# Cross stage of a three-stage decoder: the values product in three pieces over a ring of exponentials, the projections in the values banks, and the two halves merged ahead of the output product

## The chip, the cores and the metric

The kernel runs on one core of a Trainium2 chip. The metric is the device time of one execution in microseconds (us), lower is better. The number quoted is the median of three executions of the kernel before. The profile is of one further execution of the same program.

## The reference, cut to what matters

The input `x` is 16 sequences of 128 rows and 512 columns, float32. Three layers follow one another, each on a layer norm of the running `x`, each added to it:

1. a causal attention with 16 heads and one shared key/value head;
2. the cross stage, on 16 sequences of 128 channels by 512 positions. The change is here alone;
3. a gated feed-forward layer with quantised weights and rows.

```python
x = jnp.transpose(mask, (0, 2, 1))              # mask: the normed rows, 128 channels x 512 positions
qkv = x @ w_in.T + b_in                         # 3 x 128 columns
scores = einsum('bqhd,bkhd->bhqk', q, k) / sqrt(16)      # 8 heads of 16
scores = where(abs(i - j) <= 64, scores, -huge)          # a band
attn = softmax(scores);  o = einsum('bhqk,bkhd->bqhd', attn, v)
o = o @ w_out.T + b_out
y = relu(o.T) * ctx
out = einsum('nit,io->not', y, w_ct) + b_ct
```

## The kernel before, in words

`program` runs the three stages one after the other. `cross` handles one sequence `b` in a software pipeline of *steps*. Each engine has a program of its own, written out by hand: a loop over steps `b = -3 .. 17`, and in each step eight *slots* `s = 0 .. 7`. An instruction in the text runs in the order of the text on its engine, and waits on semaphores. Nothing else sets the order. `real(b)` leaves out sequences that do not exist. Note that `wait(eng, signal, n)` is in numbers of increments, so `wait(pe, v_ready, b + 2)` in step `b` waits for the values of sequence `b + 1`.

A slot stands for half a pair of heads. In slot `s` of step `b` the kernel handles two score units:

- the *maximum unit* of sequence `b + 1`: TensorE writes masks and scores into `Sm` (two PSUM banks, L754 and L762), and VectorE takes the maxima over them (L1008) before the next unit may write `Sm`;
- the *shifted unit* of sequence `b`: the same scores, less the maxima, into `Se` (two banks); ScalarE writes their exponentials to `ex` (L855) before the next unit may write `Se`.

Around these lie, once a step:

- **Projections.** `project` (L787) gives q and then k of sequence `b + 3` into the one bank `Ab`, in slots 5 and 7. Each result is split into three bfloat16 parts: `high` (ScalarE, L866), `rest` (VectorE, L998), `middle` (ScalarE, L870), `low` (GpSimd, L926). The parts of one result go to DRAM (`keep`, L953), and come back in another layout (`spread`, L960) as the tiles `Q` and `K` that step `b + 2` (for the maxima) needs.
- **Values.** The product with `wv` (L814, `Ab`), four copies into `Vw` (L1025, `head_values`), and the values product (`values`, L798): 128 small float32 matmuls of the exponentials of sequence `b - 1` into the two banks `XY`, all in slot 0. Half of the rows of `XY` are the product, the other half, by columns of ones in `Vw`, the sums of the exponentials.
- **Division.** ScalarE copies `XY` to `oU` (L882). VectorE brings the sums beside the products (`stream_shuffle`, L1048, one instruction over both halves), ScalarE takes Ln and Exp(-Ln) (L887, L889), and GpSimd multiplies (L941).
- **Output.** The output product (L838, two matmuls, one for each half `hh` of `oU`, into bank `Bb`), ReLU to `gate` (L901), the multiplication with `ctx` (L936), the product with `wct` (L825, bank `Ab`), and the addition to `X` (L1054).
- **Maxima.** Twice a step the maxima are transposed into `Bb` (`maxima_turned`, L782 and L783), split into three parts (L861, L1015, L920, L922) and sent by three small DMAs into three extra rows of `Q` (`maxima_rows`, L968). The shifted units of slots 0 and 4 wait for these.

Bank `Ab` is passed on by waits in the order v product, `wct` product, q projection, k projection. `ex` holds the four pairs of one sequence, so the exponentials of slot 0 wait for the whole values product (`pv_full`). In the last steps ScalarE also sums the feed-forward weights (L910).

The functions that the diff touches:

Of the kernel before, what the change touches and what calls it, by code (L numbers as in the profile page):

```python
# [13 lines left out]
P = 128  # L14
# [605 lines left out]


# [10 lines left out]
def setup_cross(nc, t, dram):  # L632

    with ExitStack() as ctx:
# [7 lines left out]
        names = ("wqk", "bqk", "wv", "bv", "wout", "bout", "wct", "bct")  # L642
# [8 lines left out]
        def _(sp):  # L651
            for name in names:
                dst = t[name][:, :, :] if name == "wout" else t[name][:, :]
                sp.dma_start(dst, dram[name]).then_inc(w_in, 16)
# [5 lines left out]
        @block.tensor  # L660
        def _(pe):
            pe.wait_ge(w_in, 16 * len(names))
            for hh in range(2):
                mm = pe.matmul(bv_out[:, 0:1], t["wout"][:, hh, :], t["bv"][:, hh:hh + 1], start=(hh == 0), stop=(hh == 1))
            mm.then_inc(folded, 1)
# [22 lines left out]
def cross(nc, t, dram):  # L688

    with ExitStack() as ctx:  # L690
# [12 lines left out]
        x1 = [sb(f"x1{i}", [P, D], F32) for i in range(3)]  # L703
# [5 lines left out]
        ex = sb("ex", [P, PAIRS, NT * WIN], F32)  # L709
        oU, rl = sb("oU", [P, 2, D], F32), sb("rl", [P, 2, D], F32)  # L710
        gate = sb("gate", [P, D], F32)
# [14 lines left out]
        ln_ready, rl_ready, oN_ready = sem("ln_ready"), sem("rl_ready"), sem("oN_ready")  # L726
# [17 lines left out]
        def _(pe):  # L744
# [40 lines left out]
            def project(b, at):  # L785
                wait(pe, x1_ready, b + 1)
                return pe.matmul(Ab[:, :], t["wqk"][:, at:at + P], x1[b % 3][:, :], start=True, stop=True)  # L787

            def values(b):
                wait(pe, ex_ready, SLOTS * (b + 1))  # L790
                wait(pe, v_ready, b + 1)
                wait(pe, o_ready, b)
                for tile in range(NT):
                    lo, hi = window(tile)
                    at = tile * WIN + lo - (tile - 1) * TS
                    for p in range(PAIRS):
                        for hh in range(2):
                            mm = pe.matmul(XY[32 * p:32 * p + 32, hh, lo:hi], Vw[b % 2][TS * hh:TS * hh + TS, tile, 32 * p:32 * p + 32],  # L798
                                           ex[TS * hh:TS * hh + TS, p, at:at + hi - lo],
                                           start=(tile == 0), stop=True, skip_group_check=True)  # L800
                mm.then_inc(pv_full, 1)

            def step(b):
                for s in range(SLOTS):
                    if real(b + 1):
                        maximum_scores(b + 1, s)
                    if s == 0:
                        if real(b):
                            wait(pe, gate_ready, b - 1)
                            maxima_turned(b, 1)  # L810
                        if real(b + 1):
                            wait(pe, k_rest, min(b + 3, B))
                            for c in range(KD):
                                mm = pe.matmul(Ab[:, c * P:(c + 1) * P], x1[(b + 1) % 3][:, c * P:(c + 1) * P], t["wv"][:, :],  # L814
                                               start=True, stop=True)
                            mm.then_inc(v_full, 1)
                        if real(b - 1):
                            values(b - 1)
# [7 lines left out]
                    if s == 4 and real(b + 1):  # L826
                        wait(pe, m_rest, 2 * (b + 1))
                        maxima_turned(b + 1, 0)
                    if s == 5 and real(b + 3):
                        wait(pe, k_rest, b + 3)  # L830
                        wait(pe, v_ready, b + 2)
                        wait(pe, x_new, b - 1)
                        project(b + 3, 0).then_inc(q_full, 1)
                    if s == 6 and real(b - 1):
                        wait(pe, m_rest, min(2 * (b + 1) + 1, 2 * B))
                        wait(pe, oN_ready, b)
                        for hh in range(2):
                            mm = pe.matmul(Bb[:, :], t["wout"][:, hh, :], oU[:, hh, :], start=(hh == 0), stop=(hh == 1))  # L838
                        mm.then_inc(out_full, 1)
                    if s == 7 and real(b + 3):  # L840
                        wait(pe, q_rest, b + 4)
# [804 lines left out]
```

## Time and profile before

| | us |
|---|---|
| median of 3 executions | 1332.1 (1330.04 to 1337.46) |
| the profiled execution, its own time | 1340.43 |
| its span in the profile | 1338.6 |
| mean granted TensorE clock over it | 0.936 of full speed |
| cross stage, from its first instruction after the attention stage to the last row written | 662 to 1109 |
| of it, steps 1 to 14 | 742.83 to 1065.46 |

Busy over the span: TensorE 81%, VectorE 67%, ScalarE 42%, GpSimd 37%. Positions are microseconds from the start of the span. A step is taken here from the start of its first maximum unit to the start of the next step's. The tables by stretch give, for each engine, busy time and number of instructions, then the granted TensorE clock (1.00 is 2.4 GHz, 0.50 is 1.2 GHz), the busy share of the DMA engines, and GB/s.

### The profile page before, as it was taken

What the parts mean: (1) busy time and instruction counts of PE and PEld (TensorE: products, weight loads), DVE (VectorE), ACT (ScalarE), POOL (GpSimd) and SP (SyncE); (2) the same over time, 40 slices, a digit from 0 to 9 for tenths busy, and PEclk for the clock granted to TensorE, in tenths of its full rate; (3) what the DMA queues carried; (4) which work ended last, traced back from release to release, by engine and by line L of the source; (5) the groups of instructions that cost most, each with busy time, mean ns of one, the idle gap of its engine ahead of it and who ended that gap; (6) DMA issues with size and microseconds to landing.
All of it is one profiled execution on the core that took longest, in us unless ns stands there. A gap on an engine that the chain in (4) does not pass through costs nothing. (4 is left out here: it accounts for less than half of the span.)

```text
span 1338.6 us, 24817 instructions
## 1 busy us (share of the span) xinstructions
PE 1084.5 (81%) x9368; PEld 740.6 (55%) x9384; DVE 897.1 (67%) x1677; ACT 557.6 (42%) x871; POOL 495.7 (37%) x445
## 2 busy tenths in 40 slices
PE   0799999999999999999627888798888750777775
PEld 0667776767767777775205666566566520333332
DVE  5687777777777777787345565555556437798884
ACT  3133333333333333333112565554555465355554
POOL 3243434343443434343111233233333123466653
PEclk9999999999999999999856999899999965799998
DMA  8200000000000000000174555464746103000000
GB/s 311 89 0 1 1 1 1 1 1 0 0 0 1 0 0 0 0 0 1 29 245 109 121 127 114 96 143 83 146 96 132 31 14 116 9 22 17 24 25 32
DMA packets 35502, 71.60 MB, mean 53 GB/s; under 512 B 8400, under 2 KB 21200, under 8 KB 31312
## 3 DMA queue, kind: packets, MB, share of 16 engines
q1 hardware_dynamic: 32384, 61.89, 18.9%
q10 hardware_dynamic: 2208, 4.59, 0.9%
q0 software_dynamic: 816, 3.87, 0.8%
q8 instruction: 59, 0.97, 0.3%
q14 instruction: 35, 0.29, 0.1%
HBM read 53.15 MB, written 16.78 MB: 52 GB/s over the span
## 5 line engine op out<-in xcount | busy, mean ns | idle before, releaser
L382 PE MATMUL Yb<-Wo,a_oN 128*128 128x512 f32 x512 | 232.7, 598 | 0.0
L1008 DVE TENSOR_REDUCE mx<-Sm 128x4 f32<-128x768 f32 x128 | 122.3, 955 | 94.2 <-PE Sm L762 93.6
L382 PEld LDWEIGHTS Yb<-Wo,a_oN 128*128 128x128 f32 x512 | 97.7, 192 | 99.4 <-issue 94.1
L468 POOL TENSOR_TENSOR a_ql<-a_rot,a_qh 128x512 fp32r<-128x512 f32 x64 | 83.6, 1311 | 182.0 <-ACT a_qh L437 182.0
L315 PE MATMUL Qb<-a_xTh,WqH 128*128 128x256 f32 x512 | 146.3, 286 | 2.4 <-DVE a_vl L569 2.4
L316 PE MATMUL Qb<-a_xTl,WqH 128*128 128x256 f32 x512 | 145.6, 284 | 0.0
L317 PE MATMUL Qb<-a_xTh,WqL 128*128 128x256 f32 x512 | 145.4, 284 | 0.0
L429 ACT ACTIVATE Lb<-Lb 128x512 f32<-128x512 f32 x64 | 37.2, 582 | 253.8 <-PE Ob L374 253.8
L855 ACT ACTIVATE x_ex<-Se 128x768 f32<-128x768 f32 x128 | 103.4, 808 | 77.0 <-PE Se L762 76.8
L475 POOL TENSOR_TENSOR a_pl<-a_pr,a_ph 128x512 fp32r<-128x512 f32 x64 | 83.5, 1305 | 115.1 <-ACT a_ph L424 115.1
L315 PEld LDWEIGHTS Qb<-a_xTh,WqH 128*128 128x128 f32 x512 | 99.0, 193 | 6.3 <-DVE a_vl L569 3.8
L531 DVE TRANSPOSE_TENSOR_REDUCE a_rmax<-Sb 128x16 f32<-128x512 f32 x64 | 45.9, 717 | 83.5 <-PE Sb L356 82.9
L316 PEld LDWEIGHTS Qb<-a_xTl,WqH 128*128 128x128 f32 x512 | 98.9, 193 | 2.5
L317 PEld LDWEIGHTS Qb<-a_xTh,WqL 128*128 128x128 f32 x512 | 98.8, 193 | 0.0
L513 DVE TENSOR_TENSOR a_turned<-Qb,sinS 64x512 f32<-64x512 f32 (+1 forms) x144 | 94.9, 659 | 4.5
L535 DVE COPY a_mparts<-a_rmax 32x16 f32<-32x16 f32 x256 | 91.2, 356 | 8.1
L754 PE MATMUL Sm<-band,ident_b 128*64 128x256 bf16 x512 | 54.6, 294 | 50.4 <-DVE mx L1008 26.0
L480 POOL TENSOR_TENSOR Dg<-ident,a_negm 32x512 fp32r<-32x512 f32 x64 | 66.5, 1040 | 62.2 <-DVE a_negm L539 62.2
L754 PEld LDWEIGHTS Sm<-band,ident_b 128*64 128x64 bf16 x512 | 19.7, 110 | 107.4 <-DVE mx L1008 57.5
L422 ACT ACTIVATE a_pr<-Sb 128x512 f32<-128x512 f32 x64 | 38.3, 598 | 82.6 <-PE Sb L361 82.6
L1269 PE MATMUL Gb<-gateQ,f_xqT 128*128 128x512 bf16 (+1 forms) x191 | 47.9, 375 | 29.5 <-DVE f_h L1445 27.3
L1365 POOL TENSOR_TENSOR f_hg<-f_h,g 128x512 f32<-128x512 f32 (+1 forms) x48 | 56.0, 1179 | 32.9 <-DVE f_h L1445 32.8
(195 smaller groups left out, 2518.1 us busy)
## 6 DMA issues: line engine op xcount, KB each, us to landing
K<-k_parts SPq DMA_DIRECT2D x32, 256.0 KB, 8.7
q_parts<-x_qp SPq DMA_DIRECT2D x16, 384.0 KB, 3.2
k_parts<-x_kp SPq DMA_DIRECT2D x16, 384.0 KB, 2.9
Q<-q_parts SPq DMA_DIRECT2D x16, 384.0 KB, 5.6
gate_f<-in_gateT SPq DMA_DIRECT2D x1, 5632.0 KB, 16.1
X<-in_x SPq DMA_DIRECT2D x4, 1024.0 KB, 15.8
Wo<-in_Wo ACTq DMA_DIRECT2D x1, 4096.0 KB, 14.2
Q<-q_parts SPq DMA_DIRECT2D x16, 256.0 KB, 6.4
```

Of the source, the lines that this page charges most:

```text
L315: pe.matmul(out, w_hi(k), xTh[:, k, :], start=(k == 0), stop=False)
L316: pe.matmul(out, w_hi(k), xTl[:, k, :], start=False, stop=False)
L317: mm = pe.matmul(out, w_lo(k), xTh[:, k, :], start=False, stop=(k == KD - 1))
L382: mm = pe.matmul(Yb[s % 2][:, :], oN[:, s % 2, i * P:(i + 1) * P], t["Wo"][:, HG * u + i, :], start=(i == 0), stop=(i == HG - 1))
L468: pool.tensor_tensor(rot_dst(False, True, par, r), rbuf(par, r)[:, 0:rot_width(r)], rot_dst(True, False, par, r).bitcast(F32), ALU.subtrac ...
L475: pool.tensor_tensor(pl[:, :], pr[:, :], ph[:, :].bitcast(F32), ALU.subtract).then_inc(pl_ready, 1)
L480: pool.tensor_tensor(Dg[0:32, :].rearrange("p (c i) -> p c i", i=32), t["ident"][0:32, None, 0:32].to_broadcast([32, 16, 32]), negm[:, :, ...
L513: dve.tensor_tensor(dst[to:to + hi - lo, 0:width].rearrange("p (j c) -> p j c", c=P), bank[lo:hi, 0:width].rearrange("p (j c) -> p j c", c=P),
L535: dve.tensor_copy(mparts[:, q, :], rmax[32 * q:32 * q + 32, :]).then_inc(mparts_ready, 1)
L754: pe.matmul(at, t["ident_b"][:, TS * hh:TS * hh + TS], masks, start=True, stop=True, skip_group_check=True)
L855: act.activation(ex[:, p, 4 * hf * WIN:4 * (hf + 1) * WIN].rearrange("p (j c) -> p j c", j=2), Se[:, :, 0:2 * WIN], ACT.Exp, scale=XD ** - ...
L1008: dve.tensor_reduce(mx[:, half, at:at + 4].rearrange("p (j a) -> p j a", j=2), Sm[:, :, 0:2 * WIN].rearrange("p j (a c) -> p j a c", a=2), ...
```

## The change

The change rewrites the order inside `cross`, and the layout of three weights:

- `ex` becomes a ring of six pairs (`RING`), and ScalarE waits for the values product in slot 4, not in slot 0.
- `values` is cut into tiles 0 to 2, 3 to 5 and 6 to 7 (`VALUE_TILES`), behind the shifted units of slots 0, 1 and 2.
- `project` writes q to `XY` bank 0 in slot 5 and k to `XY` bank 1 in slot 6. The k parts are taken earlier: `high` in slot 7, `middle` at the start of slot 0. `keep` of q moves to the end of the step before, and the loading of `ctx` behind the spreading of q and k.
- The v product moves from slot 0 to slot 3; `head_values` and the shuffle both to slot 4 on VectorE, the shuffle first; the `wct` product from slot 3 to slot 4, still waiting for `v_ready`.
- The copy to `oU` moves to slot 3, and Ln and Exp to slot 4. The shuffle becomes two instructions and Exp two, one for each half, with a bias that makes the factor zero in the rows that hold no product.
- GpSimd adds the two halves to `oN` (new), and the output product is one matmul, moved from slot 6 to slot 7. The ReLU moves from the end of slot 7 to slot 0 of the next step.
- `x1` has two buffers in place of three, and `normalised(b + 3)` stands in slot 4.

Outside the stage, two tiles (`onesR`, `Dg`) are allocated with the attention stage, `junk` is bfloat16, and the setup loads one more small tensor (`live`) and makes one matmul less.

The diff, cut to its core:

```diff
+RING = 6
+VALUE_TILES = ((0, 1, 2), (3, 4, 5), (6, 7))
...
-            def project(b, at):
+            def project(b, half):
...
-            def values(b):
...
+                wait(pe, (q_rest, k_rest)[half], b)
+                return pe.matmul(XY[:, half, :], t["wqk"][:, half * P:(half + 1) * P], x1[b % 2][:, :], start=True, stop=True)
+            def values(b, tiles):
+                if tiles[0] == 0:
+                    wait(pe, v_ready, b + 1)
+                    wait(pe, q_rest, min(b + 4, B))
+                    wait(pe, k_rest, min(b + 4, B))
+                    wait(pe, ex_ready, SLOTS * b + SLOTS - 1)
+                else:
+                    wait(pe, ex_ready, SLOTS * (b + 1))
+                for tile in tiles:
...
+                                           ex[TS * hh:TS * hh + TS, (PAIRS * b + p) % RING, at:at + hi - lo],
...
+                if tiles[-1] == NT - 1:
+                    mm.then_inc(pv_full, 1)
...
-                    if s == 0:
-                        if real(b):
...
-                        if real(b + 1):
...
-                        if real(b - 1):
...
+                    if s == 0 and real(b):
+                        wait(pe, gate_ready, b - 1)
+                        maxima_turned(b, 1)
+                    if s == 4 and real(b + 1):
+                        wait(pe, m_rest, 2 * (b + 1))
+                        maxima_turned(b + 1, 0)
                     if real(b):
...
-                    if s == 3 and real(b - 2):
+                    if s < len(VALUE_TILES) and real(b - 1):
+                        values(b - 1, VALUE_TILES[s])
+                    if s == 3 and real(b + 1):
+                        wait(pe, x1_ready, b + 2)
+                        wait(pe, x_new, b - 2)
+                        for c in range(KD):
+                            mm = pe.matmul(Ab[:, c * P:(c + 1) * P], x1[(b + 1) % 2][:, c * P:(c + 1) * P], t["wv"][:, :],
+                                           start=True, stop=True)
+                        mm.then_inc(v_full, 1)
+                    if s == 4 and real(b - 2):
...
-                    if s == 4 and real(b + 1):
...
                     if s == 5 and real(b + 3):
...
+                        wait(pe, o_ready, b)
...
-                    if s == 6 and real(b - 1):
+                    if s == 6 and real(b + 3):
+                        project(b + 3, 1).then_inc(k_full, 1)
+                    if s == 7 and real(b - 1):
...
-                            mm = pe.matmul(Bb[:, :], t["wout"][:, hh, :], oU[:, hh, :], start=(hh == 0), stop=(hh == 1))
...
-                    if s == 7 and real(b + 3):
...
-                        project(b + 3, P).then_inc(k_full, 1)
+                        pe.matmul(Bb[:, :], t["wout"][:, :], oN[:, :], start=True, stop=True).then_inc(out_full, 1)
...
-                if s == 0:
+                if s == 4:
...
-                act.activation(ex[:, p, 4 * hf * WIN:4 * (hf + 1) * WIN].rearrange("p (j c) -> p j c", j=2),
+                act.activation(ex[:, (PAIRS * b + p) % RING, 4 * hf * WIN:4 * (hf + 1) * WIN].rearrange("p (j c) -> p j c", j=2),
...
-            def high(dst, bias, b, full, kept, ready):
+            def high(dst, half, b, full, kept, ready):
...
-                act.activation(dst[:, 0, :], Ab[:, :], ACT.Identity, bias=bias).then_inc(ready, 1)
+                act.activation(dst[:, 0, :], XY[:, half, :], ACT.Identity, bias=t["bqk"][:, half:half + 1]).then_inc(ready, 1)
...
                 for s in range(SLOTS):
-                    if s == 0:
-                        if real(b + 2):
...
-                        if real(b):
...
-                        if real(b - 1):
...
-                    if s == 1 and real(b + 2):
...
+                    if s == 1 and real(b):
+                        maxima_high(b, 1)
                     if s == 3 and real(b - 1):
+                        wait(act, pv_full, b)
+                        wait(act, oN_ready, b - 1)
+                        act.activation(oU[:, :, :], XY[:, :, :], ACT.Copy).then_inc(o_ready, 1)
+                    if s == 4 and real(b - 1):
...
+                        for hh in range(2):
+                            act.activation(rl[:, hh, :], rl[:, hh, :], ACT.Exp, scale=-1.0,
+                                           bias=t["live"][:, hh:hh + 1]).then_inc(rl_ready, 1)
                     if s == 5 and real(b + 1):
...
                     if s == 6 and real(b + 3):
...
+                        high(qp, 0, b + 3, q_full, q_kept, q_high)
                     if s == 7 and real(b + 3):
+                        high(kp, 1, b + 3, k_full, k_kept, k_high)
...
+                    if s == 0:
+                        if real(b + 2):
+                            middle(kp, kr, b + 2, k_rest, k_mid)
+                        if real(b - 2):
+                            wait(act, out_full, b - 1)
+                            wait(act, wct_full, b - 2)
+                            act.activation(gate[:, :], Bb[:, :], ACT.Relu, bias=t["bo"][:, 0:1]).then_inc(gate_ready, 1)
                     if real(b):
...
-                    if s == 7 and real(b - 1):
...
                 if real(b + 2):
-                    low(qp, qr, b + 2, q_mid, q_low)
+                    low(kp, kr, b + 2, k_mid, k_low)
                 if real(b):
...
-                if real(b + 2):
-                    low(kp, kr, b + 2, k_mid, k_low)
                 if real(b - 1):
-                    wait(pool, rl_ready, b)
-                    pool.tensor_tensor(oU[:, :, :], oU[:, :, :], rl[:, :, :], ALU.mult).then_inc(oN_ready, 1)
+                    wait(pool, rl_ready, 2 * b)
+                    pool.tensor_tensor(oU[:, :, :], oU[:, :, :], rl[:, :, :], ALU.mult).then_inc(oU_scaled, 1)
                 if real(b + 1):
...
+                if real(b - 1):
+                    wait(pool, oU_scaled, b)
+                    wait(pool, out_full, b - 1)
+                    pool.tensor_tensor(oN[:, :], oU[:, 0, :], oU[:, 1, :], ALU.add).then_inc(oN_ready, 1)
+                if real(b + 3):
+                    low(qp, qr, b + 3, q_mid, q_low)
...
                 if real(b + 2):
-                    keep("q", qp, b + 2, q_low, q_in, Q_IN, q_kept)
+                    keep("k", kp, b + 2, k_low, k_in, K_IN, k_kept)
                 if real(b):
...
                 if real(b + 2):
-                    keep("k", kp, b + 2, k_low, k_in, K_IN, k_kept)
+                    spread("q", Q, Q_RUNS, b + 2, q_kept, q_in)
+                    spread("k", K, K_RUNS, b + 2, k_kept, k_in)
                 if real(b - 1):
...
-                if real(b + 2):
-                    spread("q", Q, Q_RUNS, b + 2, q_kept, q_in)
-                    spread("k", K, K_RUNS, b + 2, k_kept, k_in)
                 if real(b + 1):
...
+                if real(b + 3):
+                    keep("q", qp, b + 3, q_low, q_in, Q_IN, q_kept)
...
             def normalised(b):
...
+                wait(dve, v_full, b - 1)
+                dve.tensor_scalar(x1[b % 2][:, :], t["X"][:, b, :], t["scale"][:, b:b + 1], t["shift"][:, b:b + 1],
...
-            def rest(src, dst, bias, b, high_ready, low_ready, ready):
+            def rest(src, dst, half, b, high_ready, low_ready, ready):
...
+                dve.scalar_tensor_tensor(out=dst[:, :], in0=XY[:, half, :], scalar=t["bqk"][:, half:half + 1], in1=src[:, 0, :],
...
+                if b == -2:
+                    normalised(1)
                 for s in range(SLOTS):
                     if s == 0 and real(b + 2):
...
+                        rest(kp, kr, 1, b + 2, k_high, k_low, k_rest)
                     if real(b + 1):
...
-                    if s == 0:
-                        if real(b):
...
+                    if s == 1 and real(b):
+                        maxima_rest(b, 1)
+                    if s == 4 and real(b - 1):
+                        wait(dve, o_ready, b)
+                        wait(dve, oU_scaled, b - 1)
+                        for hh in range(2):
+                            ins = dve.stream_shuffle(rl[:, hh, :], oU[:, hh, :], [XD * (1 - hh) + i % XD for i in range(32)])
+                        ins.then_inc(sums_ready, 1)
+                    if s == 4 and real(b + 1):
+                        head_values(b + 1)
+                        if real(b + 3):
+                            normalised(b + 3)
+                    if s == 5:
                         if real(b + 1):
...
-                    if s == 1 and real(b - 1):
...
-                        dve.stream_shuffle(rl[:, :, :].rearrange("p a c -> p (a c)"), oU[:, :, :].rearrange("p a c -> p (a c)"),
...
-                    if s == 2 and real(b + 4):
...
-                    if s == 4 and real(b - 2):
...
-                    if s == 5 and real(b + 1):
...
+                            maxima_rest(b + 1, 0)
+                        if real(b - 2):
+                            wait(dve, wct_full, b - 1)
+                            dve.scalar_tensor_tensor(out=t["X"][:, b - 2, :], in0=Ab[:, :], scalar=t["bct"][:, 0:1], in1=t["X"][:, b - 2, :],
+                                                     op0=ALU.add, op1=ALU.add).then_inc(x_new, 1)
                     if s == 6 and real(b + 3):
...
+                        rest(qp, qr, 0, b + 3, q_high, q_low, q_rest)
```

## Rows read from the trace of the kernel before

**Rows 1.** Busy time by stretch: step 0, steps 1 to 14, rest of stage.

```profile
724.61:742.83 18.22, 14.42 (x214) 10.71 (x213) 11.61 (x18) 9.99 (x15) 3.52 (x6) 0.97 0.65 133
742.83:1065.46 322.63, 274.89 (x4834) 194.62 (x4834) 180.32 (x273) 171.96 (x245) 94.88 (x108) 0.97 0.52 110
1065.46:1109.00 43.54, 25.68 (x370) 14.04 (x370) 14.67 (x25) 24.45 (x33) 9.09 (x7) 0.71 0.05 14
```

**Rows 2.** The same view: one undisturbed step, and one that began late.

```profile
786.97:809.27 22.30, 19.68 (x346) 13.75 (x347) 13.13 (x20) 12.63 (x19) 7.12 (x8) 1.00 0.58 121
926.93:950.95 24.02, 20.96 (x347) 14.91 (x347) 12.65 (x20) 12.59 (x18) 7.11 (x8) 0.93 0.54 111
```

**Rows 3.** Timeline of step 3: start, duration, engine, line, tiles, [idle before].

```profile
785.99 0.68 ACT L901 ACTIVATE x_gate<-Bb,bo 128x512 f32<-128x512 f32 x1
...
786.97 0.41 PE L754 MATMUL Sm<-band,ident_b 128*64 128x256 bf16 x4 [0.68 <-DMA K<-k_parts]
...
787.28 0.75 DVE L998 SCALAR_TENSOR_TENSOR x_kr<-Ab,bqk,x_kp 128x512 f32<-128x512 f32 x1 [1.57 <-ACT x_kp L866]
787.62 0.30 PE L782 MATMUL Bb<-ident,mx 128*32 128x64 f32 x2
...
788.09 1.16 PE L814 MATMUL Ab<-wv,x_x 128*128 128x128 f32 x8
...
789.17 2.77 PE L798 MATMUL XY<-x_ex,Vw 64*32 64x128 f32 x128
...
792.09 1.73 DVE L1025 COPY Vw<-Ab 64x256 f32<-64x256 f32 x4 [3.07 <-PE XY L798]
...
793.63 0.63 ACT L870 ACTIVATE x_kp<-x_kr 128x512 bf16<-128x512 f32 x1
...
794.73 1.31 DVE L1048 STREAM_SHUFFLE x_rl<-x_oU 128x1024 f32<-128x1024 f32 x1
...
796.88 1.05 ACT L887 ACTIVATE x_rl<-x_rl 128x1024 f32<-128x1024 f32 x1
796.92 0.41 PE L754 MATMUL Sm<-band,ident_b 128*64 128x256 bf16 x4 [0.80 <-DVE mx L1008]
...
797.47 0.39 PE L754 MATMUL Se<-band,ident_b 128*64 128x256 bf16 x4
797.68 0.96 DVE L1008 TENSOR_REDUCE mx<-Sm 128x4 f32<-128x768 f32 x1 [0.36 <-PE Sm L762]
...
798.10 1.12 PE L825 MATMUL Ab<-x_gate,wct 128*128 128x512 f32 x2
798.51 1.69 SPq L960 DMA_DIRECT2D K<-k_parts  x4
...
799.09 2.36 POOL L941 TENSOR_TENSOR x_oU<-x_oU,x_rl 128x1024 f32<-128x1024 f32 x1 [3.60 <-ACT x_rl L889]
799.15 0.41 PE L754 MATMUL Sm<-band,ident_b 128*64 128x256 bf16 x4
...
804.34 1.98 PE L838 MATMUL Bb<-x_oU,wout 128*128 128x512 f32 x4
```

**Rows 4.** Waits of TensorE in steps 1 to 13, in us: total, times, longest.

```profile
PE Sm L754 <- DMA K<-k_parts: 15.1, 11, 3.1
```

**Rows 5.** Timeline, TensorE: the first unit of step 9 and of step 12.

```profile
926.93 0.56 PE L754 MATMUL Sm<-band,ident_b 128*64 128x256 bf16 x4 [2.14 <-DMA K<-k_parts]
...
997.98 0.41 PE L754 MATMUL Sm<-band,ident_b 128*64 128x256 bf16 x4 [1.59 <-DMA K<-k_parts]
```

**Rows 6.** Half-microsecond stretches after that late start, TensorE alone.

```profile
927.00:927.50 0.50, 0.50 (x9) 0.55 0.09 10
930.00:930.50 0.50, 0.50 (x4) 0.54 0.00 0
```

**Rows 7.** Timeline, TensorE at the lower clock: a projection, an output product.

```profile
717.17 2.07 PE L787 MATMUL Ab<-x_x,wqk 128*128 128x512 f32 x2
...
1084.00 3.69 PE L838 MATMUL Bb<-x_oU,wout 128*128 128x512 f32 x4
```

More of the change, by code:

```diff
@@ L641, in setup_cross @@
         band_in = ctx.enter_context(nc.semaphore("band_in"))
-        names = ("wqk", "bqk", "wv", "bv", "wout", "bout", "wct", "bct")
+        names = ("wqk", "bqk", "wv", "bv", "wout", "bout", "wct", "bct", "live")
         @block.scalar
@@ L662, in _ @@
             pe.wait_ge(w_in, 16 * len(names))
-            for hh in range(2):
-                mm = pe.matmul(bv_out[:, 0:1], t["wout"][:, hh, :], t["bv"][:, hh:hh + 1], start=(hh == 0), stop=(hh == 1))
-            mm.then_inc(folded, 1)
+            pe.matmul(bv_out[:, 0:1], t["wout"][:, :], t["bv"][:, :], start=True, stop=True).then_inc(folded, 1)
         @block.gpsimd
@@ L701, in cross @@
         Bb = ctx.enter_context(nc.psum_tensor("Bb", [P, 512], F32))
-        x1 = [sb(f"x1{i}", [P, D], F32) for i in range(3)]
+        x1 = [sb(f"x1{i}", [P, D], F32) for i in range(2)]
         Q, K, Vw, mx = t["Q"], t["K"], t["Vw"], t["mx"]
@@ L1045, in step @@
-                    if s == 1 and real(b - 1):
-                        wait(dve, o_ready, b)
-                        wait(dve, oN_ready, b - 1)
-                        dve.stream_shuffle(rl[:, :, :].rearrange("p a c -> p (a c)"), oU[:, :, :].rearrange("p a c -> p (a c)"),
-                                           [XD + i % XD for i in range(32)]).then_inc(sums_ready, 1)
-                    if s == 2 and real(b + 4):
-                        normalised(b + 4)
-                    if s == 4 and real(b - 2):
-                        wait(dve, wct_full, b - 1)
-                        dve.scalar_tensor_tensor(out=t["X"][:, b - 2, :], in0=Ab[:, :], scalar=t["bct"][:, 0:1], in1=t["X"][:, b - 2, :],
-                                                 op0=ALU.add, op1=ALU.add).then_inc(x_new, 1)
@@ L1056, in step @@
-                    if s == 5 and real(b + 1):
-                        maxima_rest(b + 1, 0)
+                    if s == 1 and real(b):
[6 more added lines that the diff above has]
+                        ins.then_inc(sums_ready, 1)
@@ L1058, in step @@
                     if s == 6 and real(b + 3):
-                        rest(qp, qr, t["bqk"][:, 0:1], b + 3, q_high, q_low, q_rest)
+                        rest(qp, qr, 0, b + 3, q_high, q_low, q_rest)
                     if b >= B - 1 and s % 2 == 1:
@@ L1615, in cross_layout @@
     dims = (heads[:, :, None] * XD + np.arange(XD)).reshape(-1)
[L1616 to L1618 removed]
+    by_row = heads.T.reshape(-1)
+    by_row = (by_row[:, None] * XD + np.arange(XD)).reshape(-1)
+    half = np.arange(P) // XD % 2
     return {
         "wqk": w_in[cols].T, "bqk": b_in[cols].reshape(2, P).T,
[L1621 to L1622 removed]
+        "wv": w_in[2 * P + dims].T, "bv": b_in[2 * P + by_row].reshape(P, 1),
+        "wout": w_out.T[by_row], "bout": b_out.reshape(P, 1), "wct": np.asarray(w_ct), "bct": b_ct.reshape(P, 1),
+        "live": np.where(half[:, None] == np.arange(2), 0.0, -BIG).astype(np.float32),
     }
```

69 lines of the change are left out of this document (14 added, 55 removed).

## The prediction

> **What bounds the kernel now.** I read the view by stretch first, to find the stage that the change touches and its rhythm. The cross stage takes fourteen regular steps in 322.63 us, 23.05 us each, after one short step 0 and before a tail of 43.5 us [rows 1]. TensorE is busy in 274.9 us of the 322.6, but that figure does not say that it sets the pace. An undisturbed step takes 22.30 us, one that begins late 24.02 us [rows 2].
>
> The timeline of one step shows what sets it [rows 3]. Three things are to be seen.
>
> First, the rhythm of a slot. A maximum unit starts at 796.92, its reduction on VectorE at 797.68, and lasts 0.96. So the next unit can't start before 1.72 us have gone (1.8 with the signal). TensorE itself needs 0.55 for this unit (796.92 to 797.47) and 0.63 for the shifted one (to 798.10), together 1.18. TensorE is thus free for 0.6 us in every bare slot, and work put there costs nothing.
>
> Second, slot 0. From its first unit at 786.97 TensorE goes through the turned maxima, the v product (788.09) and the values product (789.17, 2.77 us). VectorE waits 3.07 us and then copies the values (792.09). This 4 us block is serial.
>
> Third, the end of the step. The next step's first unit waits for the K tile [rows 4]: 15.1 us over eleven steps, up to 3.1. The transfer issued at 798.51 lets the next unit start at 809.27 [rows 2, 3], 10.8 us later. It is issued so late because the middle k part (793.63) stands on ScalarE behind the copy of the values product. So the loop that decides is: values product, copy, middle part, K transfer, next step.
>
> **The change, part by part, in one step.** I lay TensorE's slots end to end, with the durations of [rows 3] and the full clock. Each term runs from one maximum unit's start to the next.
>
> Slot 0: the unit 0.65 (786.97 to 787.62), turned maxima 0.47 (to 788.09), shifted unit 0.63, first values piece. It has 48 of the 128 matmuls that took 2.77, so 1.04. A new wait comes in: the turned maxima use bank `Bb`, and the ReLU that frees it now stands in this slot on ScalarE, behind the middle k part. Counted from slot 7's unit: its reduction ends at 1.72, `rest` takes 0.75, `middle` 0.63, the ReLU 0.68, so 3.8. TensorE would be there at 2.23 + 0.65 = 2.9. The wait is 0.9. Queued behind it are the shifted unit and the values piece, and ScalarE's first exponentials wait for them. Sum 3.69.
>
> Slot 1: 1.18 + 1.04 = 2.22. Slot 2: 1.18 + 0.69 (32 matmuls) = 1.87. Slot 3: 1.18 + the v product, 1.08 (788.09 to 789.17) = 2.26. In all three TensorE, no longer the reduction, sets the pace. This is what the pieces are good for: they fill the 0.6 us of slack.
>
> Slot 4 is the costly one. TensorE's `wct` product needs `v_ready` of sequence `b + 1`, because it overwrites `Ab`. VectorE gives that only after this slot's reduction (ends at 1.72), two shuffles and four copies (1.73). The shuffle over both halves took 1.31. Of a half I have no row: it is at least 0.66 each, and at most 0.8 if a fixed part is paid twice. I take 1.5 for both, since instructions of this size show such a fixed part (the 768-column reduction 0.96, the four 256-column copies 0.43 each). So `v_ready` comes at 4.95. TensorE had its own work done at 0.65 + 0.47 + 0.63 = 1.75, and idles 3.2 us. Then `wct` takes 1.05 (798.10 to 799.15). Sum 6.0. Behind the idle TensorE stands the next maximum unit, and the whole chain of maxima with it. ScalarE has a chain beside this: Ln 1.05, two Exps of at least 0.53 and at most 0.7 each behind the shuffles, then the exponentials, of the kind of the reduction in size. It ends near 6.4, when TensorE wants the shifted unit of slot 5 at 6.0 + 0.55. It is just hidden, and at its upper bound costs 0.1.
>
> Slots 5 and 6: 1.18 + projection 1.05 = 2.23 each. Slot 7: 1.18 + the output product, now half of the 1.98 us of before, 1.05 = 2.23. GpSimd's chain ahead of it: factors ready 5.6 after slot 4's start, multiplication 2.36, small maxima parts estimated under 1 (all of GpSimd's step is 7.12 [rows 2]), the new addition (half the elements, so 1.2 to 1.4). This ends at 10, and TensorE asks at 6.0 + 4.46 + 1.18 = 11.6. The cover is 1.6 us. Without it the addition would cost its 1.3.
>
> Sum of a step at the full clock: 3.69 + 2.22 + 1.87 + 2.26 + 6.0 + 6.69 = 22.73 us.
>
> The K transfer: the middle part now ends 1 us into the step. On the DMA queue the spreading stands behind the second maxima rows, which wait for `maxima_rest` in slot 1 (3.69 + 1.72 = 5.4). With two small GpSimd parts and six issues ahead (four took 1.69) K is issued at about 10, and is needed at 22.7. It took 10.8. So there are 2 us of slack, more in a longer step, and the `ctx` load is no longer in front of it. I cost it at nothing. If that cover goes, the wait of before comes back.
>
> **The clock.** Of the waits for K, 1.59 us left the clock alone, since the unit behind it ran at 0.41; 2.14 us did not (0.56, and the half microsecond behind it shows 0.55) [rows 5, 6]. 0.50 of full speed is the lower level, 1.2 GHz. It came back at about 930.4, 3.4 us after it fell. At that level a projection takes 2.07 us, not 1.12, and an output product 3.69, not 1.98 [rows 3, 7]. The stall in slot 4 is 3.2 us, longer than those that were followed by a fall, in every step. Behind it stand `wct`, two units and the q projection, all bound by TensorE, so half of the low stretch is lost. If 0 to 1.2 us of the 3.4 lie in the stall itself, the loss is 1.1 to 1.7; I take 1.5. Step 9 of before was 1.7 longer than step 3 [rows 2], which agrees in size.
>
> The Trainium skill ("TensorE: Matmul & The Clock Gate", section "HAM oscillation — how this bites in real kernels") describes a kernel in which the wait in each tile drops the clock again each time, so that every tile starts slow. That speaks against this change. By it the sum is the one with 1.5 us a step; by an undisturbed clock it is the one without. The trace of before agrees that a wait can do so, and cannot show a kernel that has one in every step.
>
> So a step takes 24.23 us, 1.18 more than the 23.05 of now, and fourteen take 16.5 us more.
>
> **Prologue and tail.** K of sequence 0 no longer waits for q's `rest` to leave the bank: 0.75 earlier. Step 0 took 18.22 [rows 1]; with no values product and no shuffle it should take 16.6 (four slots of 1.8 to 2.3, a slot 4 whose copies hold up the reduction, three more of 2.2). Step -1 gets the copies late: +0.4. Together -2.0.
>
> In the tail, no maximum units run. The first shifted unit of step 15 no longer waits for the values product (-2.0). The output products of sequences 14 and 15 took 3.69 at the low clock [rows 7] and are halved (-1.9 twice). The last values product has its first piece done (-0.9). The new addition comes in the way (+1.3), and split shuffles and Exps (+0.8). Together -4.6, with 2 us of doubt.
>
> **The sum.** 16.5 - 2.0 - 4.6 = +9.9 us against the profiled execution's own 1340.4, so 1350.3. That execution stands 8.3 us above the median. If its surplus is K waits and clock falls, which vary from one execution to the next and which the new kernel has in every step anyhow, the new one is at 1350 in all of them; if not, at 1342.0. I take **1344**.
>
> **Rivals.**
>
> - *The forecast*: the slot 4 stall, and a clock that falls in most steps. 1336 to 1356. Chance 0.50.
> - *The clock holds* (the other side). TensorE's v product and units just ahead of the stall keep it up. Then a step is 22.73, fourteen give -4.5, the ends -6.6: -11 us, 1321 from the median, 1329 from the profiled time. For it: a wait of 1.59 did nothing [rows 5]. Against: 2.14 sufficed. It decides for no loss once falls cost under 0.8 us a step. Chance 0.22.
> - *The stall is half what I work out*, because copies or shuffle come earlier than their order says. 1.6 us a step less and no fall: 14 x -1.9 - 6.6 = -33, 1300 to 1318. Against: the order on VectorE is fixed. Chance 0.08.
> - *The low stretch lasts twice as long.* 3.0 us a step: 14 x 2.65 - 6.6 = +31, 1363. Chance 0.08.
> - *The change doesn't do what it says*: K is again last, as the spreading is now behind maxima rows that come late. A step stays at 23.05: 1326 to 1332. For it: only 2 us of slack. Chance 0.12.
>
> **The numbers.** 0.5% is about what a measurement of this kernel can tell from no change: 1325.4 and 1338.8 are the bounds. Faster: most of the second case (0.15), the third, some of the fifth (0.03), a little of the first: 0.28. Same: the rest of the second (0.07), of the fifth (0.09), the low end of the first: 0.23. Slower: 0.49. The range leaves out the third and fourth cases: 1318 to 1358; the first case's own is 1336 to 1356.
>
> **What would show it.** In the new profile: no wait of the first unit for K; the values matmuls in three groups of about 1 us; in each step one TensorE idle of about 3.2 us ahead of the `wct` product, ended by the copies to `Vw`; a `wct` product of 2.07 us in most steps; an idle of 0.9 ahead of the turned maxima, ended by the ReLU; no idle ahead of the output product. The prediction is wrong if that stall is under 2 us, if `wct` runs at 1.12, or if K is waited for.

## The result, and the profile after

The changed kernel takes 1348.4 us (median of 4, 1347.4 to 1350.6) against 1331.6 us (1330.0 to 1337.5): a ratio of 1.012, 95% interval 1.0086 to 1.0154. It is slower, by 16.8 us. The prediction was 1344, in a range of 1318 to 1358.

The profiled execution has a span of 1345.6 us. First the view by stretch of the changed kernel: step 0, steps 1 to 14, the rest of the stage, and one regular step.

```profile
723.75:741.24 17.49, 14.45 (x212) 10.31 (x213) 11.87 (x18) 9.41 (x15) 4.09 (x7) 1.00 0.64 139
741.24:1075.20 333.96, 281.53 (x4806) 193.60 (x4806) 181.27 (x301) 177.03 (x258) 111.91 (x122) 0.91 0.48 106
1075.20:1116.00 40.80, 21.04 (x367) 11.50 (x366) 14.16 (x28) 25.34 (x37) 11.63 (x9) 0.77 0.05 15
839.43:863.31 23.88, 20.28 (x345) 13.81 (x344) 13.25 (x23) 13.01 (x19) 8.33 (x10) 0.93 0.51 113
```

Against [rows 1]: step 0 and what lies ahead of it are 1.6 us shorter (steps 1 to 14 start at 741.24, not 742.83), the fourteen steps take 333.96 us in place of 322.63 (+11.3), the rest 40.80 in place of 43.54 (-2.7). Together +7.0, the difference of the spans. A regular step is 23.88 us, at a mean clock of 0.93. What [rows 2] show as an undisturbed step had 1.00.

The timeline of slot 4 in step 5 of the changed kernel shows the place:

```profile
849.32 0.41 PE L757 MATMUL Sm<-band,ident_b 128*64 128x256 bf16 x4
...
849.96 0.30 PE L785 MATMUL Bb<-ident,mx 128*32 128x64 f32 x2
850.08 0.96 DVE L1017 TENSOR_REDUCE mx<-Sm 128x4 f32<-128x768 f32 x1 [1.30 <-PE Sm L765]
...
850.53 0.41 PE L757 MATMUL Se<-band,ident_b 128*64 128x256 bf16 x4 [0.15 <-DMA Q<-x_m]
...
850.96 0.72 DVE L1057 STREAM_SHUFFLE x_rl<-x_oU 128x512 f32<-128x512 f32 x1
...
851.58 0.72 DVE L1057 STREAM_SHUFFLE x_rl<-x_oU 128x512 f32<-128x512 f32 x1
...
852.19 1.71 DVE L1034 COPY Vw<-Ab 64x256 f32<-64x256 f32 x4
852.34 1.06 ACT L886 ACTIVATE x_rl<-x_rl 128x1024 f32<-128x1024 f32 x1 [3.18 <-DVE x_rl L1057]
853.42 1.33 ACT L889 ACTIVATE x_rl<-x_rl,live 128x512 f32<-128x512 f32 x2
...
853.96 1.12 PE L837 MATMUL Ab<-x_gate,wct 128*128 128x512 f32 x2 [2.72 <-DVE Vw L1034]
...
854.84 2.35 POOL L944 TENSOR_TENSOR x_oU<-x_oU,x_rl 128x1024 f32<-128x1024 f32 x1 [8.12 <-ACT x_rl L889]
...
855.02 0.53 PE L757 MATMUL Sm<-band,ident_b 128*64 128x256 bf16 x4
...
856.17 0.96 DVE L1017 TENSOR_REDUCE mx<-Sm 128x4 f32<-128x768 f32 x1 [1.69 <-PE Sm L765]
```

TensorE has done its three pieces of work by 851.2. VectorE reduces, shuffles twice (850.96, 851.58) and copies the values (852.19 to 853.9). Then `wct` starts, at 853.96. ScalarE waits 3.18 us for the shuffles, and ends Ln and the Exps at 854.75, just in time for slot 5. The view of waits of the changed kernel, steps 1 to 14 (us in total, times, longest):

```profile
PE Ab L837 <- DVE Vw L1034: 37.7, 13, 2.9
...
PE Bb L785 <- ACT x_gate L904: 8.7, 12, 0.7
```

The first row is the stall of slot 4, 2.9 us a step over 13 steps (2.72 in step 5, where the shifted unit ahead of it had itself waited for `Q`); the second is the wait for the ReLU in slot 0. Of the waits for K [rows 4] one is left, 1.41 us ahead of step 1 (741.24). From step 2 on there is none. TensorE's clock after the stall, in stretches of 1 us (busy time, clock, DMA):

```profile
854.00:855.00 1.00, 1.00 (x2) 1.00 0.96 156
855.00:856.00 1.00, 1.00 (x15) 0.58 1.00 188
857.00:858.00 1.00, 1.00 (x5) 0.50 0.90 221
858.00:859.00 1.00, 1.00 (x6) 0.71 0.07 23
859.00:860.00 1.00, 1.00 (x24) 1.00 0.06 8
```

It falls at about 855.2, 3.9 us after TensorE ran dry and 1.2 us after it got work again, and is back at about 858.6. In that stretch lie slot 5's units and its projection.

Each maximum unit's start gives the slots of step 5. Predicted and measured, in us:

| slot | predicted | measured |
|---|---|---|
| 0 | 3.69 | 3.45 |
| 1 | 2.22 | 2.31 |
| 2 | 1.87 | 1.87 |
| 3 | 2.26 | 2.26 |
| 4 | 6.0 | 5.70 |
| 5 | 2.23, and 1.5 for the clock | 3.84 |
| 6 | 2.23 | 2.23 |
| 7 | 2.23 | 2.22 |
| step | 24.23 | 23.88 |

### The profile page after: what moved, and what is told of

Same layout as the page of the kernel before. It is cut to its first block and busy times, and to the rows that moved or that the text cites. A ratio compares the mean times of both kernels' runs of the same rounds, so it can differ in the third digit from the quotient of the medians.

```text
span 1345.6 us, 24861 instructions
## 1 busy us (share of the span) xinstructions
PE 1085.3 (81%) x9350; PEld 735.1 (55%) x9350; DVE 897.9 (67%) x1709; ACT 563.8 (42%) x887; POOL 516.5 (38%) x461
## 5 line engine op out<-in xcount | busy, mean ns | idle before, releaser
L944 POOL TENSOR_TENSOR x_oU<-x_oU,x_rl 128x1024 f32<-128x1024 f32 x16 | 37.6, 2349 | 128.3 <-ACT x_rl L889 128.3
```

## The experiments

All edits are of the changed kernel, but for one of the kernel before. Ratios are against the kernel before, run on the same chip beside them (median there 1334.2 us for the first four kernels below, 1331.9 for the other three with a ratio).

**The shuffles in slot 3.** It takes 1.2 us out of VectorE's chain to TensorE.

```diff
-                    if s == 4 and real(b - 1):
+                    if s == 3 and real(b - 1):
                         wait(dve, o_ready, b)
...
                             ins = dve.stream_shuffle(...)
```

> The changed kernel with one move: the two shuffles stand in slot 3 on VectorE, behind that slot's reduction, instead of in slot 4. Theory (VectorE's order in slot 4 makes the stall, and the stall drops the clock): the copies start 1.3 us earlier, so TensorE's idle ahead of the wct product falls from 2.9 to about 1.6 us, the clock mostly holds (1.59 us of waiting left it alone before), and slots 4 and 5 shrink from 5.70 + 3.85 to about 4.4 + 2.3. A step takes about 21.1 us in place of 23.9, the kernel 1305 to 1315 us. Rival (the ScalarE chain or another wait is next at once, the stall is not VectorE's): the step stays above 23 us, the kernel above 1338. Rival (clock falls also at 1.6 us): step about 22.6, kernel about 1330.

Measured: 1319.0 us, ratio 0.987 (0.983 to 0.992), 4 us above the range that was expected. Slot 4 falls from 5.70 to 4.46, so the stall is VectorE's order. The wait is down to 1.7 us, and the clock still falls in every second step, 2, 4, 6, 8 and 10. Most of these take 22.6 us, and those between them 21.4. That is more often than expected. And slot 5 takes 2.57 in the steps at full clock, not 2.23. The timeline of step 6 of this kernel, VectorE and GpSimd, shows something new:

```profile
866.95 1.72 DVE L1034 COPY Vw<-Ab 64x256 f32<-64x256 f32 x4
...
868.58 2.35 POOL L944 TENSOR_TENSOR x_oU<-x_oU,x_rl 128x1024 f32<-128x1024 f32 x1 [5.87 <-ACT x_rl L889]
868.70 2.51 DVE L1001 TENSOR_SCALAR x_x<-X,scale,shift 128x512 f32<-128x512 f32 x1
```

The normalising of `x1`, 0.55 us in the changed kernel, takes 2.51 beside GpSimd's multiplication. In the steps at the full clock TensorE's q projection waits 0.30 us for it. In step 5:

```profile
847.33 2.52 DVE L1001 TENSOR_SCALAR x_x<-X,scale,shift 128x512 f32<-128x512 f32 x1
...
849.95 1.10 PE L791 MATMUL XY<-x_x,wqk 128*128 128x512 f32 x2 [0.30 <-issue]
```

**The copies ahead of the shuffles, both in slot 4.**

```diff
+                    if s == 4 and real(b + 1):
+                        head_values(b + 1)
+                        if real(b + 3):
+                            normalised(b + 3)
                     if s == 4 and real(b - 1):
                         wait(dve, o_ready, b)
...
-                    if s == 4 and real(b + 1):
-                        head_values(b + 1)
...
```

> The changed kernel with the four value copies ahead of the two shuffles in slot 4. Theory (two chains leave VectorE in slot 4, the one to TensorE through the copies and the one to ScalarE through the shuffles, nearly equal in length): the idle ahead of wct falls to about 1.6 us, but the shuffles end 1.7 us later, so Ln, the two Exps and slot 4's exponentials end near 8 us after the slot's start, and TensorE stands before slot 5's shifted unit for about 2.5 us with the idle moved there. Slots 4 and 5 together stay near 9 to 10 us, the kernel within 8 us of the changed one (1340 to 1356). Rival (only the copies matter): 1305 to 1320 us, as with the shuffles moved away.

Measured: 1383.4 us, ratio 1.035 (1.030 to 1.040), a step of 27.3. The mechanism is as expected, its size is not. In the timeline of step 4 of this kernel:

```profile
833.99 1.50 PE L837 MATMUL Ab<-x_gate,wct 128*128 128x512 f32 x2 [1.70 <-DVE Vw L1034]
...
835.82 1.06 ACT L886 ACTIVATE x_rl<-x_rl 128x1024 f32<-128x1024 f32 x1 [5.40 <-DVE x_rl L1061]
...
838.14 0.79 ACT L859 ACTIVATE x_ex<-Se 128x768 f32<-128x768 f32 x1
...
838.99 0.64 PE L757 MATMUL Se<-band,ident_b 128*64 128x256 bf16 x4 [2.35 <-ACT x_ex L859]
```

TensorE waits 1.70 us for the copies (833.99) and then 2.35 us for the exponentials (838.99), which stand behind Ln and both Exps. There are now two waits one behind the other, and the clock is low for 10 us of each step, from the end of slot 4 through slot 5 and most of slot 6 (these take 4.6 to 4.9, 6.7 to 7.0 and 3.4 to 3.6 us; at the full clock slot 6 is 2.2). I had counted one short fall, and the kernel came out 27 us above the range that was expected. The two chains out of VectorE in slot 4 are nearly of one length: with the shuffles first ScalarE's was hidden, with the copies first TensorE waits for it. Making one shorter at the expense of the other loses.

**TensorE kept busy through the stall.** The wait for the copies stays. The idle ahead of it is filled with matmuls whose product nobody reads (2.45 us of the 2.9; some 0.6 us of idle are left).

```diff
+                    if s == 4 and real(b - 2) and real(b + 1):
+                        wait(pe, o_ready, b)
+                        for _ in range(14):
+                            pe.matmul(XY[:, 0, 0:384], t["ident_b"][:, :], t["band"][:, 0:384], ...)
                     if s == 4 and real(b - 2):
                         wait(pe, v_ready, min(b + 2, B))
```

> The changed kernel with 14 idle-filling bfloat16 matmuls of 384 columns (about 2.3 us at the full clock) on TensorE ahead of the wait for the copies; their product is overwritten unread. The wait itself is untouched. Theory (the clock's fall is a cost of its own on top of the stall, and it is the idle that brings it): the stall stays as time but the clock shows 1.00 through it, slot 5 takes 2.2 us in place of 3.85, a step 22.2 to 22.5, the kernel 1324 to 1332 us. Rival (the low clock has another cause or costs nothing): slot 5 stays at 3.85, kernel at 1345 to 1352. Rival (the filling delays TensorE more than it saves): above 1352.

Measured: 1324.0 us, ratio 0.992 (0.989 to 0.996), a step of 22.28. Slot 4 is unchanged at 5.71, slot 5 falls from 3.84 to 2.22. The clock in that kernel, over the same place of step 5:

```profile
852.00:853.00 1.00, 1.00 (x10) 1.00 1.01 225
855.00:856.00 1.00, 1.00 (x24) 1.00 0.04 4
```

So some 24 of the changed kernel's 1348 us (26 by the ratios, 1.012 and 0.992), 1.6 in a regular step, are the clock alone, and with the idle gone the falls are gone.

**The kernel before, with the middle k part ahead of the copy of the values product.**

```diff
                             maxima_high(b, 1)
+                        if real(b + 2):
+                            middle(kp, kr, b + 2, k_rest, k_mid)
                         if real(b - 1):
                             wait(act, pv_full, b)
...
-                    if s == 1 and real(b + 2):
-                        middle(kp, kr, b + 2, k_rest, k_mid)
```

> The kernel before with one move: on ScalarE the middle k part stands in slot 0 ahead of the copy of the values product, instead of in slot 1 behind it. Theory (in the kernel before the K transfer closes the step's loop, because that part waits for the values product): K is issued about 3 us earlier, the first unit of a step no longer waits for it, a step falls from 23.05 on average to 21.5 to 22.0, the clock falls less often, and the kernel takes 1310 to 1322 us. Rival (another loop is as long, the wait for K only shows slack): within 5 us of the kernel before.

Measured: 1322.9 us, ratio 0.991 (0.988 to 0.994), 1 us above the range that was expected. The K tile is no longer waited for from step 2 on, and the clock does not fall from step 1 to step 14. But ten of the eleven steps from 2 to 12 take 22.14 us, and one 22.48, where the kernel before had 22.04 to 24.40. Slot 0 is now 6.05 us. In this kernel's waits:

```profile
PE Ab L814 <- DVE x_kr L998: 8.9, 11, 0.8
```

So K did close the step's loop before, and the prediction's reading of the profile holds. But a second wait stands right behind it, and with it the step is as long as the best steps of before: the v product waits for the k part to leave bank `Ab`. That this closes a second loop is read from the row above; no run removes it. What this edit gains is the late K transfers and the clock falls behind them, no more.

**Shuffles in slot 3, and the copies ahead of slot 4's reduction.**

```diff
+                    if s == 4 and real(b + 1):
+                        head_values(b + 1)
                     if real(b + 1):
                         maxima(b + 1, s)
...
-                    if s == 4 and real(b - 1):
+                    if s == 3 and real(b - 1):
                         wait(dve, o_ready, b)
...
-                    if s == 4 and real(b + 1):
-                        head_values(b + 1)
-                        if real(b + 3):
-                            normalised(b + 3)
+                    if s == 4 and real(b + 1) and real(b + 3):
+                        normalised(b + 3)
```

> Shuffles in slot 3, and the four value copies in slot 4 ahead of that slot's reduction; the normalising of x1 behind the reduction. Theory: the shuffles end about 1.0 us after slot 4's start, the copies at 2.7, so TensorE's idle ahead of wct falls below 1.1 us and the clock holds; slot 4 takes 3.8 us (the reduction ends at 3.7). With GpSimd's multiplication starting near 3.4, the normalising (0.54 us alone) is stretched to about 2.4 us as in the run with only the shuffles moved (2.51), and the q projection of slot 5 waits about 1 us for it. A step takes 21.0 to 21.4 us, the kernel 1302 to 1312. Rival (the clock falls also at such short waits): a step above 22, the kernel above 1316.

Measured: 1310.6 us, ratio 0.983 (0.978 to 0.989), a step of 21.37, as expected, with no fall of the clock from step 2 to step 12. Slot 4 takes 3.46, slot 5 3.57, the latter because TensorE's projection waits 1.30 us in each step for the stretched normalising. Its timeline in step 5:

```profile
840.92 2.65 DVE L1001 TENSOR_SCALAR x_x<-X,scale,shift 128x512 f32<-128x512 f32 x1
840.94 2.35 POOL L944 TENSOR_TENSOR x_oU<-x_oU,x_rl 128x1024 f32<-128x1024 f32 x1 [5.88 <-ACT x_rl L889]
...
843.67 1.10 PE L791 MATMUL XY<-x_x,wqk 128*128 128x512 f32 x2 [1.30 <-issue]
```

**The same with GpSimd's multiplication on one half of the elements.** The other half of the division is left out. There is one execution.

```diff
-pool.tensor_tensor(oU[:, :, :], oU[:, :, :], rl[:, :, :], ALU.mult)
+pool.tensor_tensor(oU[:, 0, :], oU[:, 0, :], rl[:, 0, :], ALU.mult)
```

> The run with shuffles in slot 3 and the copies ahead of the reduction, with GpSimd's multiplication by the factors cut to the first of the two halves (part of the division is left out). Theory (VectorE's normalising of x1 is held up by GpSimd's multiplication, both between SBUF tiles): with the multiplication at about 1.25 us in place of 2.35, the normalising takes about 1.5 us in place of 2.65, and a step falls from 21.4 to about 20.4. Rival (the stretch comes from something else at that place, such as ScalarE's Exps or a transfer): the normalising stays near 2.6 us.

It took 1293.3 us, the kernel before beside it 1329.9. Its timeline in the same place:

```profile
832.56 1.57 DVE L1001 TENSOR_SCALAR x_x<-X,scale,shift 128x512 f32<-128x512 f32 x1
832.57 1.27 POOL L944 TENSOR_TENSOR x_oU<-x_oU,x_rl 128x512 f32<-128x512 f32 x1 [5.87 <-ACT x_rl L889]
```

The normalising takes 1.57 in place of 2.65, shorter by the 1.08 us that GpSimd's instruction lost. A step takes 20.3, where 20.4 was expected. In both kernels VectorE's instruction starts with GpSimd's and ends 0.3 us after it.

**The ReLU ahead of the middle k part** (the two calls in ScalarE's slot 0 change places, in the changed kernel).

```diff
                     if s == 0:
-                        if real(b + 2):
-                            middle(kp, kr, b + 2, k_rest, k_mid)
                         if real(b - 2):
...
                             act.activation(gate[:, :], Bb[:, :], ACT.Relu, ...)
+                        if real(b + 2):
+                            middle(kp, kr, b + 2, k_rest, k_mid)
```

> The changed kernel with one swap: the ReLU ahead of the middle k part in slot 0 on ScalarE. Theory: the turned maxima of slot 0 no longer wait 0.7 us for bank Bb, a step takes 23.2 us in place of 23.9, and the kernel 1337 to 1341 us. Rival (TensorE isn't what the step waits for there, or the fall of the clock takes it back, since steps and low stretches come at a fixed beat): the step stays at 23.9, the kernel at 1346 to 1351.

Measured: 1337.0 us, ratio 1.003 (1.0004 to 1.006), as expected. Slot 0 falls from 3.45 to 2.86. The steps are no longer all alike: most take 23.2 to 23.3, two (6 and 9) take 21.7, because the clock did not fall in them although the stall was the same 2.9 us. Where the fall comes is not fixed to the stall either. In steps 3, 4 and 5 it came 0.1, 0.7 and 1.3 us after the start of `wct`, 23.9 us after the one before each time, and in step 6 it stayed away. In the changed kernel a step of 23.88 us keeps it at one place. What else than the idle decides on the fall, these runs do not show.

**The best version**: shuffles in slot 3; copies and then the normalising ahead of slot 4's reduction; the ReLU first. The part of the edit that is new:

```diff
+                    if s == 4 and real(b + 1):
+                        head_values(b + 1)
+                        if real(b + 3):
+                            normalised(b + 3)
                     if real(b + 1):
                         maxima(b + 1, s)
...
```

> As the run with shuffles in slot 3 and the copies ahead of the reduction, but with the normalising of x1 between the copies and the reduction, and the ReLU ahead of the middle k part in slot 0. Theory (the stretched normalising is contention with GpSimd's multiplication, which has not started then): it takes 0.54 us again, slot 4 takes 4.3 us, slot 5 2.3 us, and slot 0 2.8 us in place of 3.45. A step takes 20.0 to 20.4 us, the kernel 1290 to 1300. Rival (another chain, ScalarE's or the K transfer, now closes the step): a step of 21 us or more, the kernel above 1304.

Measured: 1297.2 us, ratio **0.972** (0.966 to 0.978), the fastest of all. Seven of the eleven steps from 2 to 12 take about 19.95 to 20.15 us, the others 20.4 to 21.3; the mean is 20.3. The clock is at 1.00 in all of them. In steps 5 and 8 (20.8 and 21.3 us) the shifted unit of slot 0 waits 0.79 and 1.29 us for the maxima rows of `Q`. The timeline of slot 4 in step 6:

```profile
857.17 0.55 DVE L1001 TENSOR_SCALAR x_x<-X,scale,shift 128x512 f32<-128x512 f32 x1
857.19 1.12 PE L837 MATMUL Ab<-x_gate,wct 128*128 128x512 f32 x2 [0.70 <-DVE Vw L1034]
857.74 0.96 DVE L1017 TENSOR_REDUCE mx<-Sm 128x4 f32<-128x768 f32 x1
...
858.05 2.35 POOL L944 TENSOR_TENSOR x_oU<-x_oU,x_rl 128x1024 f32<-128x1024 f32 x1 [5.88 <-ACT x_rl L889]
...
858.76 0.41 PE L757 MATMUL Sm<-band,ident_b 128*64 128x256 bf16 x4 [0.44 <-DVE mx L1017]
```

The normalising is back at 0.55, ahead of GpSimd's multiplication, and TensorE idles 0.70 us where it idled 2.9, and 0.44 for the reduction behind it. The reduction at 857.74, which reads PSUM, lies for its greater part beside the multiplication and still takes 0.96.

## Why the prediction was right

*K closes the loop before.* Right, and shown by the run with the early middle part. What was not said is that with K out of the way the step stays at 22.14 us, so that a change that only freed K wins 0.9%.

*The pieces of the values product fill TensorE's slack, and the bank-passing waits set slot 0.* Right to 0.1 us in slots 1 to 3. The wait for the ReLU was put at 0.9 and is 0.7, since the ReLU ends 3.6 us after slot 7's unit and not 3.8; removing it gave 0.6 us in that slot.

*The stall of slot 4.* The term that decides, put at 3.2 us, is 2.9. The shuffles were the part with no row: 1.5 was taken, and 1.23 us lie between the first's start and the copies, as the two overlap. That it is this stall is shown twice: cut to 1.7 us by the moved shuffles and to 0.7 by the moved copies, it makes the slot shorter by the same amount, 5.70 to 4.46 and to 3.46.

*ScalarE's chain just behind it, hidden.* Put at 6.4 us after the slot's start, it ended at 6.1 (Exps to 854.75, exponentials to 855.45), and slot 5's shifted unit did not wait. In step 1, which has no `wct` product ahead of it, it did: slot 5 took 7.57 us there, which I had not seen. The run with the copies first shows what it costs when it is not hidden.

*The clock.* The sum used 1.5 us a step, and it is 1.6. The detail was wrong: I expected `wct` itself to run at 2.07 us. From step 3 to step 13 it took 1.12 to 1.26, and the fall came at its end, at most 0.4 us ahead of it, with all of the low 3.4 us in TensorE's work. By the prediction's own list, a `wct` at 1.12 was a sign that it is wrong. The sign was badly chosen: it stood for a clock that holds, and the clock fell all the same, right behind that product. So the size came out with a wrong placing, and that every step had its fall is in part luck, since a step shorter by 0.6 us (the ReLU first) has none in two of eleven.

The reading of the waits of before was too simple as well. It took the length of one wait as what counts. In step 10 of the kernel before the clock fell at 961.2, and the longest wait in the 5 us ahead of it was 0.84:

```profile
957.53 0.41 PE L754 MATMUL Se<-band,ident_b 128*64 128x256 bf16 x4 [0.72 <-ACT x_ex L855]
...
958.94 0.41 PE L754 MATMUL Sm<-band,ident_b 128*64 128x256 bf16 x4 [0.70 <-DVE mx L1008]
...
961.02 0.52 PE L754 MATMUL Sm<-band,ident_b 128*64 128x256 bf16 x4 [0.84 <-DVE mx L1008]
```

And step 9 of before, 1.7 us longer than step 3, agrees less well than was said: 1.3 of it lie in slot 0, at the low clock, and 0.4 in slot 7, which waits for the next K.

The Trainium skill ("TensorE: Matmul & The Clock Gate", section "HAM oscillation — how this bites in real kernels") describes a loop in which the wait of each round drops the clock each round. The trace of the changed kernel agrees: every step from 2 to 14 has a low stretch, and with the idle filled no step from 2 to 13 has one. Shorter waits in each step did not do it: with 1.7 us every second step fell, with 1.30 none.

*K has slack, and the addition is covered.* Right; neither appears as a wait of TensorE in steps 2 to 14.

*Prologue and tail.* -2.0 was -1.6, and -4.6 was -2.7. Step 0 was put at 16.6 and took 17.5. Of the tail's terms, the last values product was to have its first piece done early, a gain of 0.9 that did not come. TensorE runs its text in order, so all three pieces stood behind the output product of slot 7 and ran as one block. In the changed kernel's timeline:

```profile
1095.00 2.08 PE L846 MATMUL Bb<-x_oN,wout 128*128 128x512 f32 x2
...
1097.01 2.82 PE L806 MATMUL XY<-x_ex,Vw 64*32 64x128 f32 x128
```

The other 1.0 us of the tail was not traced to a term.

*The sum.* +9.9 against the profiled execution, and +7.0 came. Two errors of opposite sign are in this: the fourteen steps gave +11.3 where +16.5 was put, and the ends gave -4.3 where -6.6 was put. Of the first, a regular step is 0.35 us shorter than put (slots 0 and 4), steps 13 and 14 are 1.9 and 2.1 shorter, steps 1 and 2 are 1.2 and 0.8 longer. Against the median it is +16.8. The profiled execution of before stood 8.3 us above its median, and I left open whether this surplus would carry over. It did not matter to the new kernel: its four executions lie within 3.3 us and its profiled one at 1347.4. Of the two ends, 1342 and 1350, the upper one was nearer, and the 1344 in between was low by 4.4. The reason that the prediction gives, that the surplus of before was late K transfers and clock falls, fits but is not shown: with the K waits taken out (the early middle part) six executions range over 7.1 us, and eleven of the kernel before beside them over 13.5.

## What to carry to other kernels

When work is spread over slots to fill an engine's slack, list for each slot what the *other* engines must do before this engine's next wait. Here two tasks of VectorE met in one slot, both with an engine waiting behind them; the sum of durations in that slot gave the stall before the kernel ran. The idle of 2.9 us in each round of this loop cost 1.6 us more than itself, since the clock fell behind it. The same change with four pieces of work in another order (shuffles, copies, normalising, ReLU) is 2.8% faster than before, not 1.2% slower.

## What the runs showed of the hardware

The normalising of `x1` (VectorE, one SBUF operand and two per-partition scalars) took 0.55 us alone and 2.51 to 2.65 beside GpSimd's multiplication of SBUF tiles of 2.35 us; with that at 1.27 it took 1.57. Reductions from PSUM beside the same multiplication kept 0.96, as the one at 856.17 in the changed kernel, which lies wholly beside it. The Trainium skill ("GPSIMD Engine Reference", section "Specifications") states that GpSimd shares its SBUF interfaces with VectorE, and that it contends with VectorE instructions in a 2-port mode or with two SBUF inputs. The trace agrees in that the reduction, which has no SBUF input, was left alone. The normalising has one SBUF tensor as input, and no run here shows in which mode it ran.

The granted clock fell with a wait of 2.9 us in each step of one kernel, with the same wait in nine steps of eleven of another, and with 1.7 in every second step of a third. With waits of 0.7, 0.7 and 1.30 us in each step (shuffles in slot 3, copies ahead of the reduction) and with 0.70 and 0.44 (the best version), the clock stayed at 1.00 from step 2 to step 12. One fall came behind three waits of 0.7 to 0.84 us within 4.2 us (961.2 in the kernel before). The length of one wait alone does not decide, then. Low stretches lasted 3.4 us in most steps (855.2 to 858.6 above, 927.0 to 930.5 in [rows 6]) and twice as long in a few (780.1 to 786.9 in step 2 of the changed kernel, 855.4 to 862.2 in the kernel before, behind waits of 2.94 and 3.07 us).
